# Attention denominators of a graph layer: four small products and a copy, or one wide product with a mask and a sum

## The diff under test

TensorE multiplies the exponentials of all four tiles (16 columns) with the one-hots of all four tiles (128 columns) in a single product. Of the 16 x 128 result only the blocks where both come from the same tile are wanted: VectorE multiplies by a block mask (`gat_own`, the mask is taken from `dn`) into `den16`, and sums over the four blocks into `den4` (`gat_den4`), which now has 16 rows. The sum over tiles is left to the product with `rep4`, which has 16 rows as well. ScalarE's copy goes. VectorE's two new stages stand in `gat_order` at lag 4. `den16` lies in a tile that only the message passing uses.

```diff
--- before.py
+++ after.py
...
-        den4 = sb("den4", [H, 2, W])
+        den4 = sb("den4", [T * H, 2, W])
+        den16 = selw[0:T * H, 0:2, :]
...
-        rep4 = sb("rep4", [H, P])
+        rep4 = sb("rep4", [T * H, P])
...
-            def gat_den4(k0, off, done=gat):
-                if reached(k0, off, 2, done):
-                    act.wait_ge(done["nd"], k0 + (off - 1))
-                act.wait_ge(done["den"], k0 + (off + 1))
-                nc.scalar.copy(den4[:, off % 2, :], PS[4 + off % 2][0:H, 2 * W:3 * W]).then_inc(done["den4"], 1)
-
...
-                if reached(k0, off, 3) and off - 3 < stop:
-                    gat_den4(k0, off - 3)
...
-            v.tensor_scalar(rep4[:, :], blkF[0:H, :], pF[0:H, 0:1], None, ALU.is_equal).then_inc(prep, 1)
+            v.tensor_scalar(rep4[:, :], blkF[0:T * H, :], pF[0:T * H, 2:3], None, ALU.is_equal).then_inc(prep, 1)
...
+            def gat_own(k0, off, done=gat):
+                b = off % 2
+                dve.wait_ge(done["den"], k0 + (off + 1))
+                if reached(k0, off, 2, done):
+                    dve.wait_ge(done["den4"], k0 + (off - 1))
+                v.tensor_tensor(den16[:, b, :].rearrange("p (t n) -> p t n", t=T),
+                                PS[4 + b][0:T * H, 2 * W:2 * W + T * W].rearrange("p (t n) -> p t n", t=T),
+                                dn[0:T * H, 0:T].unsqueeze(2).to_broadcast([T * H, T, W]), ALU.mult).then_inc(done["own"], 1)
+
+            def gat_den4(k0, off, done=gat):
+                b = off % 2
+                dve.wait_ge(done["own"], k0 + (off + 1))
+                if reached(k0, off, 2, done):
+                    dve.wait_ge(done["nd"], k0 + (off - 1))
+                v.tensor_reduce(den4[:, b, :], den16[:, b, :].rearrange("p (t n) -> p n t", t=T),
+                                mybir.AxisListType.X, ALU.add).then_inc(done["den4"], 1)
...
-            gat_order = ((1, gat_mx), (2, gat_e8s), (2, gat_mnew), (5, gat_tt), (1, gat_mxs), (2, gat_al0), (0,
+            gat_order = ((1, gat_mx), (2, gat_e8s), (2, gat_mnew), (4, gat_own), (5, gat_tt), (1, gat_mxs), (2, gat_al0), (4, gat_den4), (0,
...
                 pe.wait_ge(done["sel"], k0 + (off + 1))
                 pe.wait_ge(done["ex4"], k0 + (off + 1))
-                for t in range(T):
-                    i = mm(PS[4 + b][0:H, 2 * W:3 * W], ex4[:, b, H * t:H * t + H], sel[:, off % U, W * t:W * t + W],
-                           start=(t == 0), stop=(t == T - 1))
-                i.then_inc(done["den"], 1)
+                mm(PS[4 + b][0:T * H, 2 * W:2 * W + T * W], ex4[:, b, :], sel[:, off % U, :], start=True,
+                   stop=True).then_inc(done["den"], 1)
```

More of the change, by code:

```diff
@@ L342, in gnn_kernel @@
         gat_sems = {name: sem(f"gat_{name}") for name in (
-                    "selT sel pen sjT mx dg mxs ma hi r1 mid r2 e8s den den4 rhs e8 mnew dd mkept ex ex4 "
+                    "selT sel pen sjT mx dg mxs ma hi r1 mid r2 e8s den own den4 rhs e8 mnew dd mkept ex ex4 "
                     "ee R nd tt acc").split()}
@@ L897, in _ @@
                 copy_idx_extra(at)
-                for stage in (gat_pen, gat_exp, gat_den4):
+                for stage in (gat_pen, gat_exp):
                     stage(GR + at.n, 0, one_by_one(gat_sems, at.w))
@@ L1345, in _ @@
                     gat_al0, gat_al1,
-                              gat_al2, gat_al3, gat_mnew, gat_dd, gat_mkeep, gat_R, gat_tt, gat_acc):
+                              gat_al2, gat_al3, gat_mnew, gat_dd, gat_mkeep, gat_R, gat_own, gat_den4, gat_tt,
+                              gat_acc):
                     stage(k0, 0, now)
```

## The computation

```python
xh = (x @ W).reshape(-1, H, C)                 # H = 4 heads, C = 32
alpha = (xh[dst] * a_i).sum(-1) + (xh[src] * a_j).sum(-1)
alpha = jax.nn.leaky_relu(alpha, 0.2)
amax = jax.ops.segment_max(alpha, dst, num_segments=N)
ex = jnp.exp(alpha - amax[dst])
denom = jax.ops.segment_sum(ex, dst, num_segments=N)
msg = xh[src] * (ex / (denom[dst] + 1e-16))[..., None]
out = jax.ops.segment_sum(msg, dst, num_segments=N)
...                                            # three rounds of message passing, layer norms
```

## Baseline

| | before |
|---|---|
| time, median of 3 (lowest to highest) | 8157.8 us (8156.74 to 8158.44) |
| the profiled execution's own time | 8154.5 us |
| its span in the profile | 8152.7 us |
| TensorE busy | 6861.5 us (84%) |
| VectorE busy | 5682.8 us (70%) |
| ScalarE busy | 1170.1 us (14%) |
| GpSimd busy | 5965.9 us (73%) |
| mean granted TensorE clock | 0.512 of full speed |

### One profiled run, no edit

One profiled execution on the slowest core, in us unless ns is written; L12 is line 12 of the kernel. 1 busy time (PEld: TensorE's weight loads), 2 busy tenths in 40 slices (PEclk: granted clock), 3 DMA queues, 4 the chain that ended last, 5 costly groups with the idle time before them and its releaser, 6 DMA issues.

```text
span 8152.7 us, 116678 instructions
## 1 busy us (share of the span) xinstructions
PE 6861.5 (84%) x26411; PEld 4751.1 (58%) x26412; DVE 5682.8 (70%) x21428; ACT 1170.1 (14%) x3727; POOL 5965.9 (73%) x6318
## 2 busy tenths in 40 slices
PE   6888888888888888888888888888888888888888
PEld 5777777777555555555555555555555555555555
DVE  6888888888666666666666666666666666666666
ACT  3333333333300000000010000000001000000001
POOL 6777777777477777777757777777776777777776
PEclk6555555555555555555555555555556555555555
DMA  6444444444333333333343333333334333333343
GB/s 164 130 130 132 130 130 130 130 130 124 104 111 113 110 113 110 113 111 112 109 120 113 110 113 110 113 110 113 110 107 125 111 113 110 113 110 113 110 113 103
DMA packets 388915, 954.11 MB, mean 117 GB/s; under 512 B 118849, under 2 KB 165873, under 8 KB 388309
## 3 DMA queue, kind: packets, MB, share of 16 engines
q0 software_dynamic: 300288, 820.39, 35.0%
q1 hardware_dynamic: 81956, 127.65, 5.3%
q10 hardware_dynamic: 6356, 3.20, 0.2%
HBM read 919.67 MB, written 31.13 MB: 117 GB/s over the span
## 4 chain that ended last, share of the span: by engine, by line
POOL 62%; issue 22%; PE 6%; DVE 4%; DMA 3%; DVEq 1%; POOLq 1%; ACT 0%; SPq 0%; ACTq 0%
POOL G L730 62%; DMA G<-gat_rows,idx 2%; PE ps L1727 1%; PE ps L1825 1%; PE ps L1689 1%; PE ps L1816 1%; DMA G<-mp_rows,idx 1%; DVEq L1101 1%; DVE weighted L1249 0%; POOLq L725 0%; PE ps L1779 0%; PE ps L1780 0%; PE ps L1724 0%; PE ps L1716 0%; PE ps L1807 0%
## 5 line engine op out<-in xcount | busy, mean ns | idle before, releaser
L730 POOL DMA_INDIRECT G<-mp_rows,idx x4692 | 4437.1, 946 | 1560.4 <-issue 1423.3
L1816 PE MATMUL ps<-ring 128*128 128x512 f32 x2346 | 2399.5, 1126 | 398.3 <-DVE ring L1473 395.5
L1825 PEld LDWEIGHTS ps<-selw,G 128*128 128x128 f32 x9384 | 2143.1, 333 | 16.5 <-issue 16.5
L1825 PE MATMUL ps<-selw,G 128*128 128x32 f32 x9384 | 2058.2, 384 | 6.9 <-DVE selw L1512 6.9
L1488 DVE TENSOR_TENSOR pen<-ps,G 128x512 f32<-128x512 f32 x1173 | 810.6, 691 | 1705.6 <-DMA G<-mp_rows,idx 1627.5
L730 POOL DMA_INDIRECT G<-gat_rows,idx x1564 | 1487.8, 951 | 492.8 <-issue 453.6
L1807 PEld LDWEIGHTS ps<-scaled,hwin 128*128 128x128 f32 x1564 | 398.0, 310 | 1461.1 <-DVE hwin L1456 1443.8
L942 ACT ACTIVATE gate<-logit,params 128x4 f32<-128x4 f32 x1173 | 348.6, 297 | 5492.0 <-DVE logit L1505 5492.0
L1816 PEld LDWEIGHTS ps<-ring 128*128 128x128 f32 x2346 | 599.6, 316 | 491.8 <-DVE pen L1488 478.5
L1807 PE MATMUL ps<-scaled,hwin 128*128 128x128 f32 x1564 | 599.5, 487 | 297.8 <-DVE hwin L1456 295.9
L1496 DVE SCALAR_TENSOR_TENSOR junk<-pen,ps 128x512 f32<-128x512 f32 x1173 | 796.0, 679 | 2.4 <-issue 2.3
(11 more groups left out here) (203 smaller groups left out, 5869.1 us busy)
## 6 DMA issues: line engine op xcount, KB each, us to landing
G<-mp_rows,idx POOLq DMA_INDIRECT x4692
ring<-rel_dst SPq DMA_DIRECT2D x98, 512.0 KB, 4.2
ring<-rel_dst_tiles SPq DMA_DIRECT2D x288, 128.0 KB, 3.4
G<-gat_rows,idx POOLq DMA_INDIRECT x1564
mp_rows<-acc SPq DMA_DIRECT2D x36, 512.0 KB, 3.0
gat_rows<-ring SPq DMA_DIRECT2D x16, 384.0 KB, 4.8
ring<-in_x SPq DMA_DIRECT2D x48, 64.0 KB, 1.8
out<-ring SPq DMA_DIRECT2D x12, 256.0 KB, 2.3
```

The costliest lines, as they stand in the source:

```text
L730: pool.indirect_dma_start(out=Grows[:, u, t, :], out_offset=None, in_=table, in_offset=bass.IndirectOffsetOnAxis(ap=columns(stage, off)[:, ...
L1816: mm(PS[off % 2][:, :], ownT[:, off % 4, :], spread[:, off % 2, :], start=True, stop=True).then_inc(done["hk"], 1)
L1825: i = mm(PS[2 + off % 2][:, 0:W], Grows[:, off % U, t, 0:D], selw[:, off % 4, W * t:W * t + W], start=(t == 0), stop=(t == T - 1))
```

## Measured

New time over old: 1.004, so close to no change.

The changed kernel took 8190.45 us (median of 8 runs, 8187.42 to 8193.05) against 8157.73 us before (8156.6 to 8158.83): a ratio of 1.004, interval 1.0029 to 1.0051, or 33 us more.

What follows compares the result with a forecast made beforehand. GpSimd's gather was taken to bound the attention edge pass at 5.03 us a window, above VectorE's summed 4.8 to 4.9 us, so added work was hidden and removed work brought nothing: 8158.5 us, range 8152 to 8172 us.

Steps and rivals of the forecast that it cites:

- Nothing in the change touches the gather: GpSimd's gather in the attention edge pass: 1.256 us each, 5.03 us a window, bounds the pass and stays unchanged.
- VectorE's added 0.45 to 0.55 us is hidden: VectorE per attention window: new product and sum raise busy time from 4.09 to 4.55-4.65 us, under the gather's 5.03 us.
- A pause of 1.7 us at each turn, which stays: VectorE's idle time at each turn of its loop of 8 windows: 1.7 us, or 0.2 us a window, unchanged.
- The removed work brings nothing: TensorE at most a few tenths of a microsecond less, ScalarE one 159 ns copy less; off the path, so no gain.
- The way to 8186 us: VectorE's loop latency adds 0.2 us more: 5.10 us a window over 391 windows; slower by over 0.2% had chance 0.17.

## Looking back

### Why the prediction was wrong

The prediction was 8158.5 us, within 8152 to 8172 us, and it gave a chance of 0.17 to a time more than 0.2% slower. The kernel took 8190.5 us, 0.4% slower.

**The main cause.** The gathers themselves became longer: in the changed kernel they take 28.7 us more in sum, of 33 us lost, while GpSimd's idle time between them grew by less than 1 us (492.8 to 493.6 us). More than half of this comes from VectorE's new sum, which was put directly ahead of its one-hot in 16 bits. The clearest pair of kernels has all the new work but seven already met waits a window left out, and its loop at a place where no pause arises. It took 29 us more than the kernel before, with the mean gather at 969 ns instead of 951 ns. Moving the sum behind the one-hot, and nothing else, brought it to 10 us more and 956 ns.

How the two meet in the timeline of the kernel before (start us, duration us, engine, line):

```profile
1207.83 0.95 POOL L730 DMA_INDIRECT G<-gat_rows,idx  x1 [0.30 <-issue]
...
1208.20 0.17 DVE L1202 TENSOR_TENSOR al<-e,G 128x16 f32<-128x16 f32 x1
...
1208.32 0.56 DVE L1113 TENSOR_SCALAR ring<-ring,pF 128x512 bf16<-128x512 bf16 x1
```

The gather came first, took its usual 0.95 us, and the one-hot took 0.56 us where it takes 0.33 to 0.35 us undisturbed. VectorE paid, and it was not the bound. One of the longest gathers of the changed kernel:

```profile
241.88 0.15 DVE L1195 TENSOR_TENSOR al<-e,G 128x16 f32<-128x16 f32 x1
241.96 0.35 DVE L1260 TENSOR_REDUCE den<-selw 16x32 f32<-16x128 f32 x1
241.97 1.43 POOL L731 DMA_INDIRECT G<-gat_rows,idx  x1 [0.30 <-issue]
...
242.25 0.33 DVE L1106 TENSOR_SCALAR ring<-ring,pF 128x512 bf16<-128x512 bf16 x1
```

Here the sum started with the gather, the one-hot followed 0.29 us later at full speed, and the gather took 1.43 us and ended 0.82 us after the one-hot's end. The engine that sets the pace paid.

Counted over all records of the pass, the gathers for which a 16-bit one-hot starts 0 to 0.36 us behind their start are:

| kernel | gathers | mean, us |
|---|---|---|
| before | 76 | 0.959 |
| changed | 128 | 1.072 |
| changed, sum behind the one-hot | 146 | 0.957 |
| seven waits fewer, no pause | 58 | 1.268 |
| the same, sum behind the one-hot | 42 | 0.965 |
| seven waits fewer, with the pause | 193 | 1.395 |
| the same, sum behind the one-hot | 82 | 1.024 |

So with the same one-hot in the same stretch of the gather, the gathers are long where the sum stands directly ahead of it, the changed kernel among them, and moving the sum takes away most of that each time. It does not take away all: in the last kernel single gathers still reach 1.28 us. Above 0.946 us each, these gathers cost 16.1 us in the changed kernel and 1.0 us before: 15 of the 28.7 us. Another 6 us come from one-hots that start 0.45 to 0.75 us behind a gather. There the kernel before has gathers of 0.946 us and one-hots of 0.50 us, and the changed kernel has gathers of 1.002 us and one-hots of 0.34 us: the engine that pays has changed. That part stays when the sum is moved (0.974 us without the pause), so it does not hang on the order alone.

The mean gather in us by the start of the sum next to it (middles of bins of 0.04 us, between 200 and 1992 us, cases in brackets):

| sum starts, us after the gather's start | -0.28 | -0.20 | -0.12 | -0.04 | 0.04 | 0.20 | 0.36 |
|---|---|---|---|---|---|---|---|
| seven waits fewer, no pause | 1.155 (9) | 1.219 (4) | 1.323 (3) | 1.393 (5) | 1.463 (10) | 0.949 (38) | 1.110 (6) |
| changed kernel | 1.158 (35) | 1.198 (22) | 0.980 (22) | 0.945 (11) | 0.946 (22) | 0.945 (25) | 1.095 (22) |

Up to a point the gather grows by as much as the pair comes later, which is what waiting for the end of the one-hot looks like, and behind that point it is undisturbed until the later kind of meeting at 0.36 us. In the kernel with fewer waits the gather is kept waiting already while the sum runs. In the changed kernel this is rare, 5 cases of 69 where the sum starts 0.14 us before to 0.06 us behind the gather, the gather shown above among them. VectorE's own waits are in the trace too. In the changed kernel, of the 128 gathers of the table above, the 60 that started more than 0.145 us behind the end of the last wait ahead of the one-hot took 1.15 to 1.43 us, and the other 68 took 0.94 to 0.95 us. One of the seven waits left out in the other kernel stood there. This suggests that a gather is held up once VectorE has passed that wait and has the one-hot standing behind the sum. An early wait alone does not do it: in the kernel before 44 gathers meet the same condition, without a sum ahead, and none took over 0.98 us.

Over the whole pass the gathers above 1.08 us are 1 of 1564 before, 110 in the changed kernel, 80 with the new work and no pause, and 9 with the sum then moved behind the one-hot.

That the move also saves time is shown only without the pause. In the changed kernel itself, with its pause, moving the sum behind the one-hot shortened the gathers by 11.0 us in sum, and yet the kernel took 8226.9 us, 36 us more: GpSimd then waited 76.5 us over the pass for VectorE (12.8 us in the changed kernel), and the drain was 7 us longer than in the changed kernel.

The Trainium skill, page "SBUF — State Buffer", section "Who interferes with whom", says that VectorE and GpSimd share a pair of SBUF ports, that a `tensor_scalar` in a two-port mode takes it for the whole instruction, and that whichever issues first makes the other wait in full. The traces agree that either can make the other wait: the one-hot, a `tensor_scalar` on 16-bit data, took 0.56 us behind a gather, and a gather 1.43 us around it. They do not agree that this holds for the whole instruction: the one-hot above ended only 0.10 us behind the gather, and in the 76 cases of the kernel before it started within a gather and took 0.35 us on average, beside gathers of 0.959 us. The same section says that a `tensor_reduce` never contends on this chip; the sum did little harm behind the one-hot (956 ns), and its harm ahead of it is not told there.

**"Nothing in the change touches the gather."** This is the step that failed. GpSimd was rightly named as the bound, at 5.03 us a window, and it stayed the bound: in the changed kernel it waited only 3.4 us in 500 us for VectorE. But the duration of its gather was taken for a constant. It hangs on what VectorE does at that moment: the mean went from 951 to 970 ns over 1564 gathers, which is the 28.7 us. A row of the kernel before, which the prediction does not use, hinted at such meetings (1000 to 1500 us):

```profile
L1113 DVE TENSOR_SCALAR ring<-ring,pF 128x512 bf16<-128x512 bf16 x100 | 44.1, 441 | 0.0
```

The one-hot's mean is 441 ns there, against 0.35 us undisturbed.

**"VectorE's added 0.45 to 0.55 us is hidden."** The size was too high and the step was right. VectorE's busy time is 338.3 us in 400 us, or 4.30 us a window of 5.08 us, against 4.09 us: the mask product took 275 ns and the sum 351 ns, but the one-hot fell from 441 to 334 ns as it no longer waited for gathers. In the kernel without the pause, VectorE still waited 55.7 us in 500 us for TensorE.

**"A pause of 1.7 us at each turn, which stays."** It became 5 to 6 us, with 50 instruction packets in 400 us where there had been none. That was missed, but by itself it is not shown to be a cause: the kernel before with its loop moved by 39 instructions got the same loading and pauses of up to 6.4 us, and took 8152.1 us against 8154.8 us. The kernel before with only waits and semaphore counts added, 382 instructions in its loop, got the same loading too and did lose 15 us. Its gathers were not longer; GpSimd waited more for VectorE, and the drain was 7 us longer. The changed kernel shows little of that, since GpSimd's idle time is as before and the drain grew by 3 us. Beside long gathers the pause made things worse. The kernel with 340 instructions in its loop body took 8245.7 us with the pause (gathers 1007 ns) and 8183.9 us without it (969 ns), the loop being the same: with the pause 193 gathers instead of 58 met the pair in their first 0.36 us, at 1.395 us each. That VectorE, catching up after a pause, falls more often on the start of a gather is how we read it. What the changed kernel would take without its pause stays open; moved by 116 instructions it still paused, and took 8209.9 us.

**The removed work brings nothing.** This was right. On TensorE not even time was saved: eight records of 238 ns became two of 406 ns, 58.3 us of busy time in 500 us before and 59.3 us after.

**The way to 8186 us.** The prediction named a slower outcome of 8186 us, close to the 8190 us measured, but that closeness is luck. It needed VectorE at 5.10 us a window and GpSimd waiting for it; GpSimd hardly waited.

**What is left open.** With the sum behind the one-hot and no pause, 10 us remain: 7 us of gather time (1494.6 us against 1487.8 us) and 3 us of a longer drain. In that kernel the one-hots that start 0.45 to 0.75 us behind a gather make it 0.974 us long in 231 cases, where the kernel before has 0.946 us in 229; why the gather pays there now was not tested. With one short instruction between sum and one-hot the kernel stood at 15 us more than before, so that gave back 14 of the 19 us that the full move gave: being adjacent is most of the effect, but not a sharp condition. How the chip keeps the gather waiting while the sum still runs is inferred from the timeline alone.

### What to carry to other kernels

When GpSimd's indirect DMAs are the bound, their duration depends on VectorE's neighbours: look for VectorE instructions that are longer than their shape says (here 441 ns instead of 350 ns), since they are the ones that meet the gathers, and mind what is put directly ahead of them. An instruction that fits in VectorE's spare time is not free there; its place in the order was worth 19 us of the 29 us where no pause disturbed the loop, and the same move lost 36 us where one did. Compare least, median and longest of the bounding instruction, not the mean alone, and the number of instruction packets in the pass, before reasoning on shares of busy time.

### What the runs showed of the hardware that was not expected

- A gather of 0.95 us takes up to 1.48 us when a `tensor_reduce` of 0.35 us starts with it and a 16-bit `tensor_scalar` of 0.33 us follows; it ended 0.82 us after the end of the latter in the case shown. With one more wait ahead of the `tensor_scalar`, as in the changed kernel, 64 of 69 such gathers were undisturbed.
- Whether a loop's code is loaded again at each turn hung on where its body lay and not on its length alone. On VectorE 350 instructions at 454 to 803 and 340 at 463 to 802 loaded nothing. The same 350 at 493 to 842 and the same 340 at 449 to 788 loaded some 5 packets of 8 KB a turn and stopped VectorE for 6 to 8 us. So did 381 at 466 to 846 (5 to 6 us) and at 582 to 962 (up to 7.4 us), and 382 at 470 to 851 (up to 5.6 us). The exact rule was not found.
- A pause of 6 us in each turn of 40 us of a loop that is not the bound cost nothing in one kernel (8152.1 us against 8154.8 us). Another with added waits and a pause of up to 5.6 us took 15 us more.
